# An attention and mixture-of-experts layer: keys rotated by ScalarE and VectorE in place of TensorE

## The diff under test

The rotation of the keys leaves TensorE. The features of the attention's rows are kept with the even ones first and the odd ones behind, so that a pair lies in the same partition of two transposed blocks: ScalarE scales one block by the sine (`key_cross`), VectorE adds the other times the cosine (`key_sum`), and the two parts of the result are taken as before. The halves of the gate's logits are transposed and added by VectorE, instead of being folded by a matmul. The gate-up products alternate between two pairs of banks. The queues of all engines have new orders; TensorE transposes the next batch's rows ahead of the second half of weights times V. The expert loop is written out.

```diff
         def phase_b(e, step):
             for g in range(NG):
                 step(0, 0, g, first=g == 0)
-            with e.Fori(0, (E - 2) // 2) as ii:
-                for j in (1, 2):
-                    for g in range(NG):
-                        step(ii * 2 + j, j % 2, g)
+            for n in range(1, E - 1):
+                for g in range(NG):
+                    step(n, n % 2, g)
...
         def gu_bank(n, fc):
-            return PC[:, 0:2 * S] if other_bank(n, fc) else PG
+
+            if fc % 2 == 0:
+                return PG
+            return PC[:, 0:2 * S] if at(n, B - 1) and fc == KF - 1 else PC[:, 2 * S:4 * S]
...
-            def keys(n):
-                if at(n, 0):
-                    pe.wait_ge(rot_ready, 1)
+            def scores(n):
                 wait(pe, h1_hi, (n + 1) * KD)
                 wait(pe, h1_lo, (n + 1) * KD)
-                for k in range(KD):
-                    mm3(PC[:, (KD + k) * S:(KD + k + 1) * S], lambda a: ROTK[:, a, k, :],
-                        lambda a: H1_T[:, a, k, :], True, True).then_inc(k_done, 1)
-
-            def scores(n):
                 wait(pe, k_hi, (n + 1) * KD)
                 wait(pe, k_lo, (n + 1) * KD)
                 for t in range(T):
+                    if t == 2:
+                        wait(pe, mul_done, (n - 1) * KF)
...
                 for t in range(T):
-                    mm = pe.matmul(PD[:, 512 + t * E:512 + (t + 1) * E], GLT[:, t * P:(t + 1) * P], FOLD[:, :],
-                                   start=True, stop=True)
+                    mm = pe.transpose(PD[:, 512 + t * 2 * E:512 + (t + 1) * 2 * E], GLT[:, t * P:(t + 1) * P],
+                                      IDENT[0:2 * E, 0:2 * E])
...
-                if valid(i):
-                    a_times_v(i, 1)
                 if valid(i + 1):
                     x_transposes(i + 1)
+                if valid(i):
+                    a_times_v(i, 1)
...
+            def key_cross(n, j):
+
+                if j == 0:
+                    if at(n, 0):
+                        act.wait_ge(rot_ready, 1)
+                    act.wait_ge(xt_done, n + 1)
+                else:
+                    act.wait_ge(k_sum, n * KD + 1)
+                src = 1 - j
+                act.activation(KSUM[:, j, :], PC[:, src * S:(src + 1) * S], ACT.Identity,
+                               scale=KC[:, 2 - j:3 - j]).then_inc(k_cross, 1)
+
+            def key_high(n, k):
+                act.wait_ge(k_sum, n * KD + k + 1)
+                act.copy(K_T[:, HI, k, :], KSUM[:, k, :]).then_inc(k_hi, 1)
...
+            def key_sum(n, k):
+                dve.wait_ge(k_cross, n * KD + k + 1)
+                if k:
+                    dve.wait_ge(h1_hi, n * KD + 1)
+                dve.scalar_tensor_tensor(KSUM[:, k, :], PC[:, k * S:(k + 1) * S], KC[:, 0:1], KSUM[:, k, :], ALU.mult,
+                                         ALU.add).then_inc(k_sum, 1)
+
+            def key_low(n, k):
+                dve.wait_ge(k_hi, n * KD + k + 1)
+                split_lo(K_T[:, LO, k, :], KSUM[:, k, :], K_T[:, HI, k, :]).then_inc(k_lo, 1)
```

More of the change, by code:

```diff
@@ L281, in wd, with upto @@
             return W[j][:, part, 2 * WCOLS + fc * D:2 * WCOLS + fc * D + D]
-        def other_bank(n, fc):
-            return at(n, B - 1) and fc % 2 == 1 or at(n, B - 2) and fc == KF - 1
         def gu_bank(n, fc):
-            return PC[:, 0:2 * S] if other_bank(n, fc) else PG
+            if fc % 2 == 0:
+                return PG
+            return PC[:, 0:2 * S] if at(n, B - 1) and fc == KF - 1 else PC[:, 2 * S:4 * S]
+        def upto(n, count):
+            return min(n + count, B) if isinstance(n, int) else n + count
         block = ctx.enter_context(nc.Block())
@@ L314, in iteration @@
                     sp.wait_ge(v_lo, B)
+                    sp.wait_ge(k_lo, B * KD)
                     for m in (0, 2):
                         sp.dma_start(STAGE[:, m * WCOLS:(m + 1) * WCOLS], w_exp[m][0]).then_inc(w0_in, 16)
-                if valid(i + 1) and not (isinstance(i, int) and i < 0):
+                if valid(i + 1) and not at(i, -1):
                     wait(sp, x1_ready, i * 2)
                     sp.dma_start(X[:, 1 - p, :], x_v[i + 1]).then_inc(x_in[1 - p], 16)
[L320 to L326, removed]
                 if at(i, 0):
@@ L451, in a_times_v @@
                     if t == 2:
-                        wait(pe, gl_ready, n)
+                        wait(pe, gate_sum, n)
                     for q in range(T):
@@ L459, in h2_transposes @@
                 wait(pe, h2_ready, n + 1)
-                wait(pe, mul_done, n * KF)
+                wait(pe, mul_done, n * KF - 1)
+                wait(pe, ebias, upto(n, 2) * T)
                 for k in range(KD):
@@ L489, in gate_up @@
                 wait(pe, h2t_lo, (n + 1) * KD)
-                alternates = other_bank(n, fc) or at(n, B - 1) and fc > 0
-                wait(pe, mul_done, n * KF + fc - (1 if alternates else 0))
+                if fc == 1:
+                    wait(pe, at_hi, upto(n, 2) * T)
+                    wait(pe, at_lo, upto(n, 2) * T)
+                if fc >= 2:
+                    wait(pe, mul_done, n * KF + fc - 1)
                 for half, w in ((0, wg), (1, wu)):
@@ L543, in iteration @@
                     modulations(1)
+                    rotation_rows()
                     return
-                if valid(i):
-                    keys(i)
-                if at(i, 0):
-                    rotation_rows()
                 if valid(i - 2):
@@ L669, in standardise1 @@
                 wait(act, h1r_ready, n)
+                wait(act, k_lo, n * KD)
                 for t in range(T):
@@ L672, in standardise1 @@
                                           bias=NMR[0][:, t:t + 1], scale=RS[0][:, t:t + 1])
-                last.then_inc(xh1, 1)
+                    if t % 2:
+                        last.then_inc(xh1, 1)
             def standardise2(n, p):
@@ L682, in standardise2, with h1_high @@
                 last.then_inc(xh2, 1)
[L684 to L687, removed]
+            def h1_high(n, k):
+                act.copy(H1_T[:, HI, k, :], PC[:, k * S:(k + 1) * S]).then_inc(h1_hi, 1)
+            def key_cross(n, j):
[11 more added lines that the diff above has]
+                act.copy(K_T[:, HI, k, :], KSUM[:, k, :]).then_inc(k_hi, 1)
             def v_high(n):
@@ L711, in shared_weights_hi, with squares @@
                 act.copy(W[0][:, HI, m * WCOLS:(m + 1) * WCOLS], W_RAW[m]).then_inc(w_hi, 1)
-            def squares(n, tiles):
-                for t in tiles:
-                    act.wait_ge(av_done, n * T + (t // 2 + 1) * 2)
+            def squares(n, half):
+                if half == 0:
+                    act.wait_ge(av_done, n * T + 2)
+                else:
+                    act.wait_ge(u_read, n * 2 + 2)
+                for t in (2 * half, 2 * half + 1):
                     wait(act, ssq_done, n * T + t)
@@ L778, in iteration @@
                     act.copy(GLT[:, :], PD[0:2 * E, 512:512 + S]).then_inc(gate_read, 1)
-                    hidden(i - 1, 0)
                 if valid(i + 1):
                     standardise1(i + 1, 1 - p)
+                if valid(i - 1):
+                    gelu(i - 1, 0)
                 if valid(i):
-                    squares(i, (0, 1))
+                    squares(i, 0)
                 if valid(i - 1):
-                    hidden(i - 1, 1)
+                    gelu(i - 1, 1)
+                    hidden_hi(i - 1, 0)
+                if valid(i + 1):
+                    key_cross(i + 1, 0)
+                if valid(i - 1):
+                    hidden_hi(i - 1, 1)
+                if valid(i + 1):
+                    h1_high(i + 1, 1)
                 if valid(i):
-                    squares(i, (2, 3))
+                    out_scale(i, 0)
                 if valid(i + 1):
-                    h1_high(i + 1)
-                if valid(i - 1):
-                    hidden(i - 1, 2)
+                    key_cross(i + 1, 1)
+                    key_high(i + 1, 0)
+                    h1_high(i + 1, 0)
+                if valid(i):
+                    squares(i, 1)
+                if valid(i - 1):
+                    gelu(i - 1, 2)
+                if valid(i + 1):
+                    key_high(i + 1, 1)
+                if valid(i - 1):
+                    hidden_hi(i - 1, 2)
                 if at(i, B):
@@ L842, in row_stats, with ln1_mean @@
                 last.then_inc(mv, 1)
+            def ln1_mean(n):
+                wait_apart(dve, st1, n + 1)
+                for t in range(T):
+                    last = dve.bn_aggr(MV[0][:, t, :], ST[0][:, t, :])
+                last.then_inc(mv1, 1)
             def ln1_stats(n, p, loads):
@@ L850, in _ @@
             raw, sw = flat(ROT[:, :, :]), flat(ROT_SW[:, :, :])
+            for h in range(2):
+                dve.tensor_copy(PICK[:, h, :], IDENT[:, 0:P:2])
```

(152 more changed lines are left out.)

172 lines of the change are left out of this document (97 added, 75 removed).

## The program it belongs to

```python
def givens_rotate(r, x):
    g = r.reshape(-1, 2)
    g = g / jnp.linalg.norm(g, axis=-1, keepdims=True)
    xp = x.reshape(x.shape[:-1] + (x.shape[-1] // 2, 2))
    c, s = (g[:, 0], g[:, 1])
    y0 = c * xp[..., 0] - s * xp[..., 1]
    y1 = c * xp[..., 1] + s * xp[..., 0]
    return jnp.stack([y0, y1], axis=-1).reshape(x.shape)
...
h = _layernorm(x, axis=-1) * (1 + ca) + sa
x = x + ga * attention(h, rot_w, scale, bias)     # softmax of rotated q with rotated k, times rotated v, normed
h = _layernorm(x, axis=-1) * (1 + cb) + sb
x = x + gb * ffn(h, gate_w, Wg, Wu, Wd, Ws_g, Ws_u, Ws_d)
```

## Where the time went without the edit

| what | value |
|---|---|
| median of 3 runs | 2363.18 us (2358.26 to 2363.24) |
| profiled execution | 2360.59 us, span 2358.7 us |
| TensorE, weight loads | 97%, 85% busy |
| VectorE, ScalarE, GpSimd | 63%, 51%, 61% busy |
| granted TensorE clock | 0.992 of full speed |
| key matmuls, 540 to 720 us | 30 in 5 batches, about 36 us a batch |
| start to start, 128x256 matmul (612.12 to 612.24 us) | 0.12 us |
| start to start, 128x512 matmul (610.19 to 610.42 us) | 0.23 us |
| TensorE waits over 1190 to 2300 us put down to issue | 4.4 us in 5 waits |

### Its profile

One profiled execution on the slowest core, in us unless ns is written; L12 is line 12 of the kernel. 1 busy time (PEld: TensorE's weight loads), 2 busy tenths in 40 slices (PEclk: granted clock), 3 DMA queues, 4 the chain that ended last, 5 costly groups with the idle time before them and its releaser, 6 DMA issues.

```text
span 2358.7 us, 40220 instructions
## 1 busy us (share of the span) xinstructions
PE 2285.4 (97%) x13676; PEld 2002.7 (85%) x13676; DVE 1483.5 (63%) x2823; ACT 1197.0 (51%) x2330; POOL 1436.2 (61%) x1351
## 2 busy tenths in 40 slices
PE   6999999999999999999989999999999999999997
PEld 4788888888888888888778888888888888888886
DVE  6676776877877777788575555545455555555543
ACT  4666676766766766666543333333333333333332
POOL 4466566566566566575545666666666666666664
PEclk8999999999999999999999999999999999999999
DMA  3121221221212212212244443444444444443433
GB/s 103 59 72 65 76 73 64 77 71 65 76 61 77 76 60 76 77 61 77 74 108 81 90 86 60 89 83 88 90 81 62 87 86 88 89 84 59 88 60 45
DMA packets 82967, 179.37 MB, mean 76 GB/s; under 512 B 12240, under 2 KB 47216, under 8 KB 82832
## 3 DMA queue, kind: packets, MB, share of 16 engines
q0 software_dynamic: 49152, 67.14, 17.9%
q1 hardware_dynamic: 33680, 110.27, 14.0%
HBM read 110.03 MB, written 67.34 MB: 75 GB/s over the span
## 4 chain that ended last, share of the span: by engine, by line
PE 54%; DVE 1%; POOL 1%; issue 1%; DMA 1%; ACT 1%; SPq 0%; DVEq 0%; POOLq 0%
PE ps L370 17%; PE ps L371 17%; PE ps L372 17%; PE ps L522 2%; DMA stage<-in_wd 1%; PE ps L437 0%; PE ps L480 0%; POOL out L1381 0%; POOL x_rows L1319 0%; PE ps L473 0%; PE ps L463 0%; DVE hidden_f L964 0%; DVE hidden_f L1221 0%; ACT gelu L704 0%; PE ps L412 0%
## 5 line engine op out<-in xcount | busy, mean ns | idle before, releaser
L370 PE MATMUL ps<-x_t,weights 128*128 128x512 f32 x1536 | 614.4, 400 | 14.0 <-issue 4.6
L1381 POOL DMA_INDIRECT out<-x_rows,step_token x256 | 418.5, 1635 | 320.7 <-DVE x_rows L1200 261.9
L371 PE MATMUL ps<-x_t,weights 128*128 128x512 f32 x1536 | 601.7, 392 | 0.0
L372 PE MATMUL ps<-x_t,weights 128*128 128x512 f32 x1536 | 600.7, 391 | 0.0
L370 PE MATMUL ps<-weights,hidden 128*128 128x256 f32 x2048 | 585.0, 286 | 9.4 <-POOL hidden L1281 5.8
L371 PE MATMUL ps<-weights,hidden 128*128 128x256 f32 x2048 | 581.8, 284 | 0.0
L372 PE MATMUL ps<-weights,hidden 128*128 128x256 f32 x2048 | 581.8, 284 | 0.0
L812 ACT ACTIVATE gelu<-ps 128x512 f32<-128x512 f32 x256 | 152.8, 597 | 538.7 <-PE ps L372 538.7
L1221 DVE TENSOR_TENSOR hidden_f<-gelu,ps 128x512 f32<-128x512 f32 x256 | 175.6, 686 | 382.0 <-ACT gelu L812 381.9
L370 PEld LDWEIGHTS ps<-weights,hidden 128*128 128x128 f32 x2048 | 394.6, 193 | 18.8 <-issue 7.1
L371 PEld LDWEIGHTS ps<-weights,hidden 128*128 128x128 f32 x2048 | 394.7, 193 | 7.3
(11 more groups left out here) (179 smaller groups left out, 3633.8 us busy)
## 6 DMA issues: line engine op xcount, KB each, us to landing
mod_b<-mod_rows SPq DMA_DIRECT2D x32, 640.0 KB, 5.2
x_rows<-in_x SPq DMA_DIRECT2D x32, 512.0 KB, 3.5
h_rows<-stage SPq DMA_DIRECT2D x32, 512.0 KB, 2.9
out<-y_rows SPq DMA_DIRECT2D x32, 512.0 KB, 2.6
stage<-in_wg SPq DMA_DIRECT2D x16, 512.0 KB, 3.6
stage<-in_wd SPq DMA_DIRECT2D x16, 512.0 KB, 5.9
stage<-in_wu SPq DMA_DIRECT2D x16, 512.0 KB, 4.8
sa_ca_b<-mod_rows SPq DMA_DIRECT2D x31, 256.0 KB, 4.7
```

The costliest lines, as they stand in the source:

```text
L370: pe.matmul(o, lhs(HI), rhs(HI), start=start, stop=False)
L371: pe.matmul(o, lhs(HI), rhs(LO), start=False, stop=False)
L372: return pe.matmul(o, lhs(LO), rhs(HI), start=False, stop=stop)
L1381: pool.indirect_dma_start(out=out_rows, out_offset=bass.IndirectOffsetOnAxis(ap=ICUR[g][:, t:t + 1], axis=0), in_=X1[:, g % 2, t * D:(t + ...
```

## Expected

TensorE was taken to bound the attention and shared-expert batches. Keys 43, banks 6 and loop 3, less 10 for the longer chain, gave 42 us, 2363 to 2321 us; likeliest 2320 us, range 2298 to 2348 us.

## On the chip

Faster: a run takes 2.4% less time than it did.

The changed kernel takes 2304.99 us (2304.09 to 2306.78, four runs) against 2362.72 us for the kernel before in the same session: a ratio of 0.9763, with a 95% interval of 0.9748 to 0.9778. The profiled execution has a span of 2302.3 us, 56.4 us less than before.

A forecast was written before the change was run, and what follows sets the result against it.

The forecast's parts named there:

- the main cause: Attention and shared-expert batches: removing six key matmuls from TensorE saves 1.36 us a batch, 43 us over 32 batches.
- the gate transposes replace as many fold matmuls, no gain: Gate in each batch, on TensorE: transposes take the place of an equal number of fold matmuls, saving nothing.
- The loop: Expert stage: writing the expert loop out returns at most about 4.6 us of issue idle; 3 us counted.
- The banks: Gate-up products: halves alternating between banks shrink hidden waits for the product, perhaps 0.2 us a batch, 6 us.
- Whatever leaves TensorE there shortens the span as long as no new wait fills the hole: Attention and shared-expert batches: TensorE, busy 119.61 of 120 us, sets the pace, so work removed from it shortens the span.
- The longer chain to the keys: Transposed rows to keys: chain of 8 to 9 us, TensorE covers about 8.3; 0.3 us a batch lost, 10 us.

## Looking back

### Why the prediction came out as it did

The forecast was 2320 us, in a range of 2298 to 2348; measured were 2304.99. The direction and the main cause were right, and the fall, 57.7 us, was larger than the 42 us forecast.

**The main cause: TensorE has less to issue in each batch.** The prediction priced the six key matmuls at 1.36 us a batch, 43 us in all, by the distance between their starts. With six such matmuls put back into the changed kernel, ahead of the scores, it took 2342.67 us, 37.7 us more. That is the largest share of the 57.7 us. With the banks and queues of the kernel before, the saving does not come: leaving the key matmuls out there, and nothing else, gave 1.7 us.

**The step that failed: "the gate transposes replace as many fold matmuls, no gain".** The prediction counted operations in the diff. On the chip each fold ran as two matmul instructions and each transpose as one, so a batch gave 0.99 us for eight records before and 0.36 us for four after: 20 us over 32 batches. With this change alone the kernel before fell by 13.0 us; the scores of its last batch started 19.2 us earlier, and the expert loop, still a loop there, lost 6 us again. The number of instructions stood in the groups of the kernel before, 40 for five batches.

**The loop.** The prediction took the 4.6 us of idle time put down to issue as the most that the loop's returns cost, and counted 3. With the loop written out alone the kernel before fell by 7.4 us, and in the trace of the changed kernel the loop's stretch is 8.5 us shorter. Part of the returns' cost was listed under a product of VectorE that came last before TensorE went on.

**The banks.** The prediction counted alternating banks as 0.2 us a batch on top. The gaps gave more: gate-up went from 11.31 to 11.05 us, and 0.23 us behind the keys went with them, 0.49 us together, of which 0.25 us came back in longer stretches of the other products. What the prediction missed is that the gain of the keys hangs on the banks. When the key matmuls were left out of the kernel before and nothing else was moved, the time fell by 1.7 us only, because the fourth gate-up quarter then waited 1.41 us in a batch for its one pair of banks, 47.5 us in all. With a second pair of banks the fall was 8.0 us, since the scores now waited for the keys' low part; with the keys' parts also moved forward the kernel was 26.5 us slower than before, with two other waits of about 1 us a batch. The changed kernel shows none of these waits from 480 to 660 us. "Whatever leaves TensorE there shortens the span as long as no new wait fills the hole" was the right sentence, but the condition was not followed to the next instruction of TensorE: in the kernel before the hole is filled at once, and the gain needs banks and queues arranged together. The Trainium skill, "Perfetto Trace Analysis", section "Matmuls", advises that independent groups rotate through banks so that emptying one overlaps the next group's matmuls; the 1.41 us wait is what one pair of banks cost here once no other matmuls stood between the two quarters.

**The longer chain to the keys.** The prediction put the chain from the transposed rows to the keys at 8 to 9 us, TensorE's other work meanwhile at 8.3 us, and counted 0.3 us a batch lost, 10 us. In the steady batches nothing is lost: the chain takes 7.8 us in the batch read, TensorE covers 8.4, and the scores follow the fourth quarter after 0.23 us. In the last four batches the scores wait 1.34 to 1.36 us each for the keys' low part, 5.4 us; VectorE also has two rounds of the selection to do there, which is the likely reason and was not tested. The first two batches lose 7.8 us by the scores of the third, but little of it to the keys: of 24.1 us of TensorE's waits 7.5 are for the keys' low part, where before 5.8 of 15.1 us were for the low parts of rows and keys. The rest are waits for the exponentials and for the rows of both layer norms, which the prediction did not count.

Added up, 43 for the keys, 20 for the fold, 8.5 for the loop and 8 for the gaps (0.49 less 0.25 us a batch) are about 80 us. Against the steady gain of 2.23 us a batch, the first two batches lose about 12 us, the last four 7 and those in between 3; 57.7 us remain. So the forecast came as near as it did partly by luck: the fold, the loop and the gaps gave some 27 us more than it counted, and the losses were some 22 us where it counted 10.

**What stays open.** No run took the second pair of banks or the new orders out of the changed kernel, so their shares there aren't separated; that one pair of banks and the old order each suffice to undo most of the keys' gain is shown only in the kernel before. Why the loop's returns cost 6 us more when only the gate was changed is open too.

### What to carry to other kernels

Work taken from a full engine pays only if what it covered is gone too: before counting it as gain, look at which wait the next instruction of that engine would meet in its place, and at the one behind that. Where a matmul is replaced by a transpose, count the instructions in the trace and not the calls in the program. And a queue's order is part of a change: copies placed earlier, for a wait that was real, made this kernel slower by pushing back others.

### What the runs showed of the hardware

A matmul that folds a 32x128 fp32 block into 16 columns ran as two matmul instructions, and a transpose of the same block as one: four folds took TensorE 0.99 us, four transposes 0.36 us. Each of the six returns of the expert loop cost TensorE 1.2 to 1.9 us in the kernel before (steps of 18.8 to 19.5 us against 17.6), and the trace puts two of them down to another engine. In the program where only the gate was changed the same loop body's returns cost 2.1 to 3.6 us each; the waits behind them sum to 7.2 us in the one and 12.7 us in the other.
